# A two-layer gated cross-attention and mixture-of-experts kernel: the shared expert's chunks of a layer written as one sequence, its slot table built in parts, and one group's products moved from GpSimd to VectorE

**Profiler page.** How to read it: one execution, slowest core, us unless ns; L and a number is a source line. 1 busy time by engine, 2 the same in 40 slices (tenths; PEclk the granted TensorE clock), 3 DMA queues, 4 the chain that set the end, 5 groups by cost and what they waited for, 6 DMA issues and landing times.

```text
span 903.5 us, 12816 instructions
## 1 busy us (share of the span) xinstructions
PE 849.7 (94%) x3892; PEld 601.9 (67%) x3892; DVE 376.5 (42%) x1361; ACT 292.5 (32%) x693; POOL 176.4 (20%) x202
## 2 busy tenths in 40 slices
PE   6999999999989999999959999999989999999995
PEld 5787786666656766776647888765746666666653
DVE  3689988441211222222246666558111111111117
ACT  2577774320112222122115455531012222222220
POOL 4011101121001222122020100012103333333321
PEclk9999999997998999999979999989799999999998
DMA  7266569003000011012055474400001111111126
GB/s 209 70 195 185 170 204 340 12 0 120 1 34 19 24 36 35 25 36 81 12 144 195 155 240 136 144 21 1 24 6 47 43 45 47 43 47 47 42 62 205
DMA packets 49707, 79.12 MB, mean 88 GB/s; under 512 B 6279, under 2 KB 32397, under 8 KB 49645
## 3 DMA queue, kind: packets, MB, share of 16 engines
q1 hardware_dynamic: 25936, 37.91, 13.9%
q10 hardware_dynamic: 17804, 24.91, 8.3%
q0 software_dynamic: 5904, 15.50, 5.8%
HBM read 65.43 MB, written 12.87 MB: 87 GB/s over the span
## 4 chain that ended last, share of the span: by engine, by line
PE 74%; DVE 3%; issue 2%; ACT 1%; DMA 1%; POOL 0%; SPq 0%; DVEq 0%; ACTq 0%; POOLq 0%
PE ps L1189 25%; PE ps L1204 13%; PE ps L1138 8%; PE ps L1108 7%; PE ps L1212 4%; PE ps L941 2%; PE ps L993 2%; PE ps L1020 2%; PE ps L1083 2%; PE ps L1026 2%; PE ps L1173 1%; PE ps L1059 1%; PE ps L984 1%; DMA work<-returned 1%; PE ps L971 1%
## 5 line engine op out<-in xcount | busy, mean ns | idle before, releaser
L1189 PE MATMUL ps<-expert_weights,work 128*128 x616 | 233.5, 528 | 0.8 <-issue 0.7
L1189 PEld LDWEIGHTS ps<-expert_weights,work 128*128 128x128 f32 x616 | 114.6, 193 | 85.5 <-issue 55.0
L1204 PE MATMUL ps<-expert_weights,work 128*128 x532 | 128.2, 383 | 1.6 <-ACT work L844 1.6
L1204 PEld LDWEIGHTS ps<-expert_weights,work 128*128 128x128 f32 x532 | 99.1, 190 | 39.3 <-issue 25.3
L1823 POOL DMA_INDIRECT returned<-work,ints x56 | 55.4, 989 | 281.2 <-PE ps L1173 228.8
L844 ACT COPY work<-ps 128x512 f32<-128x512 f32 x56 | 32.8, 586 | 212.0 <-PE ps L1212 212.0
L1683 DVE TENSOR_TENSOR work<-work,ps 128x512 f32<-128x512 f32 x35 | 24.1, 688 | 134.8 <-PE ps L1189 134.8
L1770 POOL TENSOR_TENSOR x_stream<-x_stream,layer_constants 112x256 f32<-112x256 f32 x32 | 25.0, 781 | 187.7 <-DVE expert_weights L1362 175.2
L1680 DVE SCALAR_TENSOR_TENSOR work<-ps,work 128x352 f32<-128x352 f32 x42 | 24.5, 584 | 88.4 <-ACT work L837 66.9
L1814 POOL DMA_INDIRECT work<-xn_rows,ints x41 | 40.0, 975 | 105.9 <-PE ps L1173 72.6
L1668 DVE COPY work<-ps 128x256 f32<-128x256 f32 x56 | 23.8, 425 | 82.1 <-PE ps L1204 82.1
(11 more groups left out here) (299 smaller groups left out, 1294.0 us busy)
## 6 DMA issues: line engine op xcount, KB each, us to landing
expert_weights<-in_L_ffn_W_dram ACTq DMA_DIRECT2D x24, 512.0 KB, 4.8
work<-in_ctx_dram SPq DMA_DIRECT2D x32, 336.0 KB
expert_weights<-in_L_ffn_w_eDF_dram ACTq DMA_DIRECT2D x8, 704.0 KB, 5.0
expert_weights<-in_L_ffn_w_eDF_dram SPq DMA_DIRECT2D x8, 704.0 KB, 8.8
xn_rows<-expert_weights ACTq DMA_DIRECT2D x32, 112.0 KB, 2.9
work<-returned SPq DMA_DIRECT2D x16, 224.0 KB, 3.3
expert_weights<-mask_rows SPq DMA_DIRECT2D x16, 164.1 KB, 3.6
expert_weights<-in_L_ffn_w_eFD_dram ACTq DMA_DIRECT2D x4, 640.0 KB, 6.9
```

The lines of the kernel that those rows point to most:

```text
L1189: ins = mm(ps[:, 2 * half + h, 0:l.FH], m.gT[:, u % 2, k], w.rearrange("p a f -> p (a f)"), start=(k == 0), stop=(k == KD - 1))
L1204: ins = mm(ps[:, 7, 0:D], m.midT[0:r, c], w, start=(c == 0), stop=(c == l.FC - 1))
```

**Old kernel.**

- median of 3 runs: 901.02 us (899.88 to 901.75)
- the profiled execution: 905.39 us, of which the span from first to last instruction is 903.5 us
- PE busy: 849.7 us, 94%
- PEld busy: 601.9 us, 67%
- DVE busy: 376.5 us, 42%
- ACT busy: 292.5 us, 32%
- POOL busy: 176.4 us, 20%
- mean granted clock of PE: 0.97

**Computes.**

```python
x = x + tanh(g_xattn[0]) * L0_xattn(layernorm(x), ctx, mask)
x = x + tanh(g_ffn[0])   * L0_ffn(layernorm(x))        # E=8, K=1, F=704
x = x + tanh(g_xattn[1]) * L1_xattn(layernorm(x), ctx)
x = x + tanh(g_ffn[1])   * L1_ffn(layernorm(x))        # E=8, K=2, F=512

# inside a feed-forward part
scores = x @ router                       # top K experts of each token, and their gates
routed = sum over the K experts of (silu(x @ w1[e]) * (x @ w3[e])) @ w2[e]
shared = (silu(x @ ws1) * (x @ ws3)) @ ws2
out    = shared + routed
```

**Change tried.** PE's order in `shared` becomes one sequence over all groups: a chunk, and then the back of the chunk before it, also across the border between groups (a group's last back stands behind the next group's first chunk). The first two backs of group 0 move into the last two turns of attention. The ranks stand behind the first chunk of group 1. The slot table is made in parts of half a layer's one-hot matrices, 2 in layer 0 and 4 in layer 1, each into a PSUM bank that is free at that point; the parts stand between the chunks and backs of group 2, VectorE adds them up in `found`, and `slots` reads from there. The last two backs of the last group go into the routed stage: one between the turns of tiles 0 and 1, which now use bank 2, one behind the gate and up products of tile 0; the results of that group are read by VectorE after tile 0's middle product, in an order in which the banks that are needed first come first.

The middle products of group 1 are now made by VectorE out of PSUM, at written places inside its dispatch operations; ScalarE's copies of the up half in that group and GpSimd's products are gone. ScalarE's gates (a Sigmoid) move behind the first SiLU of group 1. VectorE waits for GpSimd's index constants (`iota_done`) two operations later than before.

```diff
+def read_order(l):
+    return (1, 2, 0, 3) if l.n == 0 else (1, 0, 2, 3)
+def table_bank(part):
+    c = (part + 1) // 2
+    return (c + 1) % 2 + (0 if part % 2 else 2)
...
 # ScalarE, shared
-                        if g == 1 or late:
+                        if late:
...
                             nc.scalar.copy(m.midT_s[0:r, c], up).then_inc(m.up_copied.sem, 1)
+                        if g == 1 and c == 0:
+                            gates(l)
...
-                gates(l)
                 for g in range(1, l.early):
                     group(g)
...
 # TensorE, attention
+                    if i >= NB + 3:
+                        back(l, 0, i - NB - 3)
                     if 0 <= i - DRAIN < l.FC:
                         first_chunk(l, i - DRAIN)
...
-            def table(l):
+            def table(l, part):
                 m = B[l.n]
-                pe.wait_ge(m.tab_ready.sem, m.tab_ready.at(1))
-                n, cols = NB * l.K, (2 - l.n) * l.tiles
-                for j in range(n):
-                    ins = mm(ps[:, 2, 0:cols], m.ohc[0:T, j], m.tab[0:T, j], start=(j == 0), stop=(j == n - 1))
+                cols, n = (2 - l.n) * l.tiles, 2 * l.FC + (part + 1) // 2
+                if part == 0:
+                    pe.wait_ge(m.tab_ready.sem, m.tab_ready.at(1))
+                if part % 2:
+                    pe.wait_ge(m.silu_ready.sem, m.silu_ready.at(n))
+                else:
+                    pe.wait_ge(m.mid_ready.sem, m.mid_ready.at(n))
+                first = part * NB // 2
+                for j in range(first, first + NB // 2):
+                    ins = mm(ps[:, table_bank(part), 0:cols], m.ohc[0:T, j], m.tab[0:T, j], start=(j == first),
+                             stop=(j == first + NB // 2 - 1))
                 ins.then_inc(m.tab_done.sem, 1)
...
+            def shared(l):
+                a, m = A[l.n], B[l.n]
+                for c in range(2, l.FC - 1):
+                    back(l, 0, c)
...
+                last = (0, l.FC - 1)
+                for g in range(1, l.early):
                     for c in range(l.FC):
-                        back(0, c)
-                        if c == 2:
+                        chunk(l, g, c)
+                        if (g, c) == (1, 0):
                             ranks(l)
-                    for g in range(1, l.early):
-                        group(g)
-                        if g == 1:
-                            table(l)
...
+                        if (g, c) == (l.early - 1, l.FC - 1):
+                            return
+                        if g == 2 and 0 <= 2 * c - 1 < 2 * l.K:
+                            table(l, 2 * c - 1)
+                        back(l, *last)
+                        if g == 2 and 2 * c < 2 * l.K:
+                            table(l, 2 * c)
+                        last = (g, c)
...
 # TensorE, routed
-                pe.wait_ge(m.shared_read.sem, m.shared_read.at(GT * l.early))
...
+                    if i == 0:
+                        back(l, g, l.FC - 1)
...
                 turn(0, 0)
+                back(l, g, l.FC - 2)
...
 # VectorE
+            def middle(l, g, c):
+                m = B[l.n]
+                n = g * l.FC + c
+                r = l.rows(c)
+                dve.wait_ge(m.silu_ready.sem, m.silu_ready.at(n + 1))
+                if (g, c) == (1, 0):
+                    dve.wait_ge(m.shared_done.sem, m.shared_done.at(1))
+                if not l.half(c):
+                    dve.wait_ge(m.up_done.sem, m.up_done.at(ups(l, g, c)))
+                up = ps[r:2 * r, c % 2, 0:GN] if l.half(c) else ps[0:r, 2 + c % 2, 0:GN]
+                v_.tensor_tensor(m.midT_s[0:r, c], m.silu_s[c % 2][0:r], up, ALU.mult
+                                 ).then_inc(m.mid_ready.sem, 1)
...
+                middle(l, 1, 0)
                 results(l, 0)
...
+                middle(l, 1, 1)
                 v_.tensor_tensor(c2[0:T], c1[0:T], m.ntile[0:T], ALU.subtract).then_inc(own.sem, own.one())
...
+                middle(l, 1, 2)
                 n = NB * l.K
...
+                if l.n:
+                    middle(l, 1, 3)
                 v_.scalar_tensor_tensor(m.pmf[0:T], m.tlf[0:T], -float(P), m.posf[0:T], ALU.mult, ALU.add
...
+                if l.n == 0:
+                    for c in range(3, l.FC):
+                        middle(l, 1, c)
...
+            def found_part(l, part):
+                m = B[l.n]
+                found = ps[:, table_bank(part), 0:(2 - l.n) * l.tiles]
+                dve.wait_ge(m.tab_done.sem, m.tab_done.at(part + 1))
+                if part == 0:
+                    v_.tensor_copy(m.found, found).then_inc(m.tab_read.sem, 1)
+                else:
+                    dve.wait_ge(m.tab_read.sem, m.tab_read.at(part))
+                    dve.nop(nofuse=True)
+                    v_.tensor_tensor(m.found, m.found, found, ALU.add).then_inc(m.tab_read.sem, 1)
...
 # GpSimd, dispatch
-                for c in range(l.FC):
-                    middle(l, 1, c, l.FC)
```

More of the change, by code:

```diff
@@ L1144, in shared @@
-                if not late:
-                    for c in range(l.FC):
-                        back(0, c)
-                        if c == 2:
-                            ranks(l)
-                    for g in range(1, l.early):
-                        group(g)
-                        if g == 1:
-                            table(l)
-                else:
-                    group(NB // GT - 1)
+                if c == 0 and g:
+                    pe.wait_ge(m.shared_read.sem, m.shared_read.at(GT * g))
@@ new lines, in back, with chunk @@
+                pe.wait_ge(m.mid_ready.sem, m.mid_ready.at(g * l.FC + c + 1))
+                r = l.rows(c)
+                for j in range(GT):
+                    ins = mm(ps[0:T, 4 + j, 0:D], m.midT_s[0:r, c, j * T:(j + 1) * T], m.ws_back[0:r, c],
+                             start=(c == 0), stop=(c == l.FC - 1))
+                if c == l.FC - 1:
+                    ins.then_inc(m.shared_done.sem, 1)
+            def chunk(l, g, c):
+                m = B[l.n]
+                n = g * l.FC + c
+                r = l.rows(c)
+                if l.half(c):
+                    pe.wait_ge(m.silu_ready.sem, m.silu_ready.at(n - 1))
+                    pe.wait_ge(m.mid_ready.sem, m.mid_ready.at(n - 1))
+                    both(l, g, c, c % 2)
+                    return
+                for half, bank, free, done in ((0, c % 2, m.silu_ready, m.gate_done),
+                                               (1, 2 + c % 2, m.mid_ready, m.up_done)):
+                    pe.wait_ge(free.sem, free.at(n - 1))
+                    if c == 1 and l.half(l.FC - 1):
+                        pe.wait_ge(m.mid_ready.sem, m.mid_ready.at(n - 1))
+                    if g == 1 and c == 0:
+                        pe.wait_ge(m.silu_ready.sem, m.silu_ready.at(n))
+                        pe.wait_ge(m.up_copied.sem, m.up_copied.at(n))
+                    if g == 1 and c == 1:
+                        pe.wait_ge(m.ranks_read.sem, m.ranks_read.at(2))
+                    part = 2 * c - 3 if half == 0 else 2 * c - 2
+                    if g == 2 and 0 <= part < 2 * l.K:
+                        pe.wait_ge(m.tab_read.sem, m.tab_read.at(part + 1))
+                    pe.nop(nofuse=True)
+                    for k in range(KD):
+                        ins = mm(ps[0:r, bank, 0:GN], m.ws_gu[:, half, k, c * P:c * P + r],
+                                 xnT[:, k, bass.ds(g * GN, GN)], start=(k == 0), stop=(k == KD - 1))
+                    ins.then_inc(done.sem, 1)
@@ new lines, in shared_late @@
+            def shared_late(l):
+                a, m = A[l.n], B[l.n]
+                pe.wait_ge(m.rsilu_ready.sem, m.rsilu_ready.at(l.tiles * l.halves))
+                pe.wait_ge(m.rmid_ready.sem, m.rmid_ready.at(l.tiles * l.halves))
+                pe.wait_ge(m.gT_ready.sem, m.gT_ready.at(l.tiles))
+                pe.wait_ge(m.midT_a.sem, m.midT_a.at(l.tiles))
+                pe.wait_ge(m.y_ready.sem, m.y_ready.at(l.tiles))
+                g = NB // GT - 1
+                for c in range(l.FC):
+                    chunk(l, g, c)
+                    if c:
+                        back(l, g, c - 1)
+                back(l, g, l.FC - 1)
@@ L1222, in _ @@
                 routed(l)
-            shared(LAYERS[1], late=True)
+            shared_late(LAYERS[1])
         @block.vector
@@ L1448, in results @@
                 dve.wait_ge(m.shared_done.sem, m.shared_done.at(g + 1))
-                for j in range(GT):
+                for j in (read_order(l) if g == l.early - 1 else range(GT)):
                     xt = tile_of(xs, g * GT + j)
@@ L1725, in _ @@
             own.base, own.n = 0, n + GT * l.early
-            shared(l, late=True)
+            results(l, NB // GT - 1)
             dve.wait_ge(m.shared_read.sem, m.shared_read.at(NB))
```

145 lines of the change are left out of this document (59 added, 86 removed).

**Outcome.** Change in run time: -2.8%.

| | before | after |
|---|---|---|
| median | 901.35 us (899.88 to 901.75, 4 runs) | 875.59 us (872.29 to 878.71, 4 runs) |
| the profiled execution | 905.39 us, span 903.5 | 875.38 us, span 873.6 |
| PE busy | 849.7 us, 94% | 827.2 us, 95% |
| mean granted clock | 0.97 | 0.986 |

The ratio is 0.9717 with a 95% interval of 0.9679 to 0.9754. The change makes the kernel 2.8% faster; 877 us had been predicted, in a range of 868 to 887.

What follows compares the result with a forecast made beforehand. PE bounds the kernel (74% of the chain of waits), through idle time, work and low clock. Savings of 13.5 us in layer 0 and 10.2 in layer 1, 23.7 off the 901.02 median, gave 877 us, range 868 to 887.

Steps and rivals of the forecast that it cites:

- The table and its chunks: Layer 0: at full clock the slot table saves 3.1 us and the two chunks behind it 2.3.
- The entry: Layer 0's entry to the routed stage: 2.86 us idle and tile 0's low clock go, 5.4 us saved.
- the wait at the table: Layer 1: PE newly waits 2.4 us for VectorE's tab_ready before the table, bounds 0.4 to 4.4.
- The clock behind it: Layer 1: PE's clock falls behind the new wait at the table, costing 2.8 us; bounds nothing to 2.8.
- The wait at the ranks: Layer 1: PE arrives before VectorE's selection has given the ranks and newly waits 1.2 us.
- the wait for GpSimd: Group 1: PE's wait for GpSimd's last product goes, saving 0.7 us in layer 0 and 2.2 in layer 1.
- A: Rival: the clock holds behind layer 1's wait at the table, 2.8 us less, 874 us; chance 0.20.
- B: Rival: the table's parts do not hold the clock in either layer, 8 us more, 885 us; chance 0.16.
- C: Rival: layer 1's gathered token rows come late for PE's turn, up to 2 us more, 879 us; chance 0.07.
- D: Rival: GpSimd's products did not stretch VectorE's operations; 2.0 us more at layer 1's table, 879 us; chance 0.07.
- E: Rival: VectorE becomes the bound of layer 1's groups 1 and 2, slower, 915 us; chance 0.03.
- F: Rival: no change within 0.2%, the kernel's end being set by transfers between the stages; chance 0.02.

Runs made afterwards that it cites:

- entry_undone: Changed kernel with the last two backs and the last group's results ahead of the routed stage again, PE waiting for them; 885.61 us, ratio 0.9855.
- whole_table: Changed kernel with the slot table in one piece, between group 1's last back and group 2's second chunk; 881.14 us, ratio 0.9798.
- attention_backs_undone: Changed kernel with the first two backs of group 0 behind attention again, not in its last turns; 878.91 us, ratio 0.9756.
- gpsimd_products: Changed kernel with group 1's up halves copied by ScalarE and multiplied by GpSimd again, in both layers; 872.48 us, ratio 0.9688.
- borders_gpsimd: Changed kernel with group 1's products on GpSimd and each group's last back ahead of the next group's first chunk again; 873.24 us, ratio 0.9694.

**Why the prediction was right, and where its terms were off.**

- **Layer 0**, 13.5 predicted, 14.2 measured. The table and its chunks (5.4) cost 3.4 when the parts are undone; with no wait ahead of it the long table took 4.82 us there, not 6.55. The entry (5.4) costs 5.4 to 5.8, the attention backs (2.0) cost 1.5, or 3.2 where the clock falls.
- **Layer 1**, 10.2 predicted, 12.7 measured. The mis-sized term is the wait at the table, 1.51 for 2.4: I counted three places in which GpSimd held VectorE, and L1600 of the earlier trace rows was a fourth, 0.81 of its 2.13 us. The clock behind it cost 1.7 (4.95 less the 3.25 of entry_undone) for 2.8. The wait at the ranks was 1.06 for 1.2; there my terms add up to 599.8 for the end of PE's last router, not 599.6, and so to a wait of 0.9.
- **The step that did not hold** is the wait for GpSimd as something that the move of the products removes (0.7 and 2.2): the new order alone removes it, as VectorE's products alone do.
- **What was luck.** 877 lies closer to the median of 875.59 than the working deserves: the two stretches gained 26.9 us where the sum had 23.7. That the clock fell behind layer 1's wait, as I had put, was a choice between two rows, and in the two executions of entry_undone it held.
- **Rivals.** A did not occur in the two executions of the changed kernel, though it did in entry_undone. B is refuted by the clock of 1.00 through layer 0's parts and by whole_table; only in one of the 12 traces with parts did layer 0's clock fall behind the first of them (attention_backs_undone). C came true in small: a first turn 0.44 late, where a margin of 0.6 was put (its 1.4 us is counted to the start of the chunk behind the table; from the table's end it is 1.2). D is refuted by gpsimd_products. E: PE does not wait for VectorE ahead of a back in group 1. F is refuted by the result.
- **The signs.** Tile 1 of layer 0 starts at 261.58 instead of near 266 to 267 only because this execution began 4.8 us sooner. The wait ahead of the first part is under the 2 to 3 us named, and the entry of layer 1 is not quite free of idle time (the 0.44).
- **Left open.** The prices of the table, the entry, the attention backs, and the borders together with the products (borders_gpsimd), each read with the rest in place, add up to 11 to 13 of the 14.2 us in layer 0 and 7 to 10 of the 12.7 in layer 1. What remains would be the place of the ranks and of the wait for GpSimd's constants, or idle spells that cost more together than singly; no run separates these. What decides in a given moment whether the clock falls is open as well.

**What to carry to other kernels.**

Fill idle spells of the engine that sets the time with work that is due anyway, and cut long runs of small matmuls into parts between large ones: here the backs at the two entries gave 8.3 to 8.5 us, and the parts of the tables 7.7. Before moving work from one engine to another to remove a wait, try whether a later place in the program hides it, for then the move is worth next to nothing, as here. Two engines that meet at one point go in step from there: time gained ahead of it returns as the next wait, and only shortening the longer of the two paths behind it helps, as the halved one-hot tables did.

**What was not expected of the hardware.**

- One program gave a granted clock of 1.00 and of 0.63 for the same 24 matmuls in two executions (attention_backs_undone, 5.41 and 8.35 us), and once 0.66 over a chunk with no idle time directly ahead of the table part before it. In layer 1, behind a wait of 1.5 to 1.8 us and the first table part, the clock fell in 6 of 8 traces (it held in the two of entry_undone); behind a wait of 0.65 or none, in none of 4. A price for a lost clock that is read from one execution is one draw.
- Four GpSimd products of 448 columns, each 1.1 to 1.8 us long, held VectorE up by 3.4 us, most of it at operations of under 0.2 us.
